# One-core six-layer pipeline: mapped queries over four PSUM banks, new engine orders, setup split by first use, a third down-weight buffer

## What was changed

- The four groups of `a_qp` alternate between the banks psS, psW (c = 0) and psC's two (c = 1), and run by heads first. A group waits for the evictions of the group two before it. In exchange the first of them that writes psC waits for the routing of the tile four behind, and `c_xt` waits until psC is emptied.
- Each engine's list of stages is a new one.
- The constants are loaded in order of first use: `x` of tile 0, the two raw feed-forward weights, then the identity, `wq` and `wkT`, then the context of tile 0, then all the rest. VectorE quantises the weights right after the first norm; the small products and copies of setup (`late`) come after the first pass through each list.
- The zero rows of `expert_in` are written in passes 1 and 2 by DRAM to DRAM copies from the sync queue, not at the start from ScalarE's queue.
- The widened down-weights `ex_w2f` have three buffers, and the widened up-weights wait for the up product of the expert two before, not for its down product.

```diff
@@ -146,35 +143,35 @@
 
 
 TENSOR_ORDER = listed("""
-    1:a_z.5 3:d_tr.4 3:d_tr.5 1:a_tr.6 4:c_wo 2:f_up 3:d_av.2 1:a_z.6 3:d_s.3 1:a_tr.7 4:m_xt 1:a_z.7 4:m_gu
-    1:a_v 3:d_tr.6 3:d_tr.7 2:f_ht 1:a_y 2:f_down 0:a_xt 4:m_out 0:a_q 3:d_av.3 0:a_qp.0.0 3:d_r 0:a_qp.0.1
-    0:a_qp.1.0 3:d_o 0:a_qp.1.1 1:b_xt 0:a_s.0 1:b_qkv 2:d_xt 3:c_xt 0:a_s.1 2:d_g 3:c_qkv 2:d_s.0 0:a_tr.0
-    1:b_qkt 0:a_s.2 0:a_z.0 1:b_s 2:d_tr.0 2:d_tr.1 3:c_s 0:a_tr.1 0:a_s.3 0:a_z.1 2:d_av.0 1:b_tr 2:d_s.1
-    0:a_tr.2 0:a_s.4 1:b_av 0:a_z.2 1:b_aot 2:d_tr.2 2:d_tr.3 0:a_tr.3 0:a_s.5 1:b_wo 0:a_z.3 2:d_av.1 3:c_tr
-    0:a_tr.4 2:d_s.2 0:a_s.6 0:a_z.4 3:c_av 0:a_tr.5 0:a_s.7 1:f_xt 3:c_aot
+    2:f_xt 1:a_z.4 4:c_av 3:d_tr.4 1:a_tr.5 1:a_s.7 4:c_aot 1:a_z.5 3:d_tr.5 2:f_up 1:a_tr.6 4:c_wo 3:d_av.2
+    1:a_z.6 3:d_s.3 4:m_xt 1:a_tr.7 1:a_z.7 4:m_gu 1:a_v 3:d_tr.6 2:f_ht 3:d_tr.7 1:a_y 2:f_down 4:m_out
+    3:d_av.3 0:a_xt 3:d_r 0:a_q 3:d_o 1:b_xt 0:a_qp.0.0 0:a_qp.1.0 0:a_qp.0.1 0:a_qp.1.1 0:a_s.0 1:b_qkv 3:c_xt
+    0:a_s.1 2:d_xt 3:c_qkv 2:d_g 1:b_qkt 0:a_tr.0 0:a_s.2 2:d_s.0 0:a_z.0 1:b_s 0:a_tr.1 0:a_s.3 2:d_tr.0
+    2:d_tr.1 3:c_s 2:d_av.0 0:a_z.1 1:b_tr 2:d_s.1 0:a_tr.2 1:b_av 0:a_s.4 1:b_aot 0:a_z.2 2:d_tr.2 2:d_tr.3
...
-        ex_w13f, ex_w2f = late.cut(2, DC, 2 * EI), late.cut(2, D)
+        ex_w13f, ex_w2f = late.cut(2, DC, 2 * EI), late.cut(3, D)
...
+        mapped_ps = Signal(sem("mapped_ps"), 4)
+        mapped_even, mapped_odd = Signal(sem("mapped_even"), 4), Signal(sem("mapped_odd"), 4)
+        mapped_banks = [[psS[:], psW[:]], [psC[:, 0], psC[:, 1]]]
...
+            load_x(Tile(0))
+            for dst, src in raw_loads:
+                sp.dma_start(dst, src).then_inc(s_raw, 16)
+            for dst, src in first:
+                sp.dma_start(dst, src).then_inc(s_first, 16)
+            load_context(Tile(0))
             for dst, src in once:
                 sp.dma_start(dst, src).then_inc(s_once, 16)
...
+                if 1 <= t.c <= 2:
+                    for n in range(E // 2 * (t.c - 1), E // 2 * t.c):
+                        sp.dma_start(expert_in[bass.ts(n, CAP), :], a["c_zero_rows"]).then_inc(s_zero, 16)
...
-            pe.wait_ge(s_once, 16 * len(once))
-            pe.wait_ge(s_diag, 16 * len(diag_loads))
-            pe.wait_ge(s_setup_pool, 9)
+            pe.wait_ge(s_setup_pool, 8)
             pe.wait_ge(s_setup_dve, 2)
-            mm(psW[:, 0:2], ones[:], wsum[:], True, True)
-            mm(psW[:, P:2 * P], diag[:, 0, :], diag[:, 1, :], True, True).then_inc(s_setup_pe, 1)
-            for c in range(DC):
-                ins = mm(psS[:, c * D:(c + 1) * D], diag[:, 2, :], woT_x[:, c, :], True, True)
-            ins.then_inc(s_setup_pe, 1)
-            pe.wait_ge(s_setup_dve, 14)
-            pe.wait_ge(s_setup_act, 3)
+            mm(psD[:, 0, 0:2], ones[:], wsum[:], True, True).then_inc(s_setup_pe, 1)
+
+            def late():
+                pe.wait_ge(s_once, 16 * len(once))
+                pe.wait_ge(s_diag, 16 * len(diag_loads))
+                mm(psD[:, 1, 0:P], diag[:, 0, :], diag[:, 1, :], True, True).then_inc(s_setup_pe, 1)
+                for c in range(DC):
+                    ins = mm(psD[:, 0, c * D:(c + 1) * D], diag[:, 2, :], woT_x[:, c, :], True, True)
+                ins.then_inc(s_setup_pe, 1)
...
             def a_qp(t, c, g):
-                n = 2 * c + g
-                pe.wait_ge(front.sem, front.at(t, f"qk{n - 1}" if n else "qT"))
+                n = 2 * g + c
+                if n == 0:
+                    pe.wait_ge(front.sem, front.at(t, "qT"))
+                if n == 1 and t.back(4).exists:
+                    pe.wait_ge(route.sem, route.at(t.back(4), "hot_pos"))
+                if n >= 2:
+                    pe.wait_ge(mapped_even.sem, mapped_even.at(t, n - 2))
+                    pe.wait_ge(mapped_odd.sem, mapped_odd.at(t, n - 2))
                 for j in range(4):
                     for half in range(2):
                         rows = slice(DH * half, DH * half + DH)
-                        ins = mm(psSW[half][:, j * P:(j + 1) * P], wkT[rows, 4 * g + j, c * P:(c + 1) * P],
+                        ins = mm(mapped_banks[c][half][:, j * P:(j + 1) * P], wkT[rows, 4 * g + j, c * P:(c + 1) * P],
                                  qT[rows, 4 * g + j, :], True, True)
-                ins.then_inc(front.sem, 1)
+                ins.then_inc(mapped_ps.sem, 1)
 
             def a_s(t, u):
                 b, quarter = divmod(u, 4)
                 if u == 0:
-                    pe.wait_ge(front.sem, front.at(t, "qk3"))
+                    pe.wait_ge(mapped_even.sem, mapped_even.at(t, 2))
+                    pe.wait_ge(mapped_odd.sem, mapped_odd.at(t, 1))
                     pe.wait_ge(in_cx[t.par], t.landed(3))
+                if u == 2:
+                    pe.wait_ge(mapped_even.sem, mapped_even.at(t, 3))
+                    pe.wait_ge(mapped_odd.sem, mapped_odd.at(t, 3))
                 if u >= 1:
                     pe.wait_ge(exp_done.sem, exp_done.at(t, u - 1))
...
             def c_xt(t):
+                if t.c + 3 < TILES:
+                    pe.wait_ge(mapped_even.sem, mapped_even.at(t.back(-3), 3))
+                    pe.wait_ge(mapped_odd.sem, mapped_odd.at(t.back(-3), 3))
...
+            def quantise_weights():
+                dve.wait_ge(s_raw, 16 * len(raw_loads))
+                for k in range(2):
+                    dve.tensor_reduce(wsum[:, k:k + 1], raw[:, k * DC * FF:(k + 1) * DC * FF], AX.X, ALU.add,
+                                      apply_absolute_value=True).then_inc(s_setup_dve, 1)
+                dve.wait_ge(s_setup_pe, 1)
+                dve.tensor_scalar(wmean[:], psD[:, 0, 0:2], 1.0 / (D * FF), EPS, ALU.mult, ALU.max).then_inc(s_setup_dve, 1)
+                dve.wait_ge(s_setup_dve, 3)
+                dve.reciprocal(wscale[:], wmean[:]).then_inc(s_setup_dve, 1)
+                dve.tensor_scalar(wdeq[:], wmean[:], 1.0 / 127.0, None, ALU.mult).then_inc(s_setup_dve, 1)
+                n = 5
+                for k, out in enumerate((up_w, down_w)):
+                    w = raw[:, k * DC * FF:(k + 1) * DC * FF]
+                    dve.wait_ge(s_setup_dve, n)
+                    dve.tensor_scalar(w, w, wscale[:, k:k + 1], -1.0, ALU.mult, ALU.max).then_inc(s_setup_dve, 1)
+                    dve.wait_ge(s_setup_dve, n + 1)
+                    dve.tensor_scalar(w, w, 1.0, MAGIC, ALU.min, ALU.add).then_inc(s_setup_dve, 1)
+                    dve.wait_ge(s_setup_dve, n + 2)
+                    dve.tensor_scalar(out[:].rearrange("p c n -> p (c n)"), w, -MAGIC, None, ALU.add).then_inc(s_setup_dve, 1)
+                    n += 3
+
+            def late():
+                dve.wait_ge(s_setup_pe, 3)
+                dve.tensor_scalar(gx[:], psD[:, 1, 0:P], -(D ** -0.5), None, ALU.mult)
+                dve.tensor_copy(vo[:].rearrange("p c n -> p (c n)"), psD[:, 0, :])
+                dve.tensor_copy(identb[:], ident[:])
+                dve.tensor_copy(beforeb[:], before).then_inc(s_setup_dve, 3)
...
+            def a_nx(t):
+                a_norm(t)
+                if t.c == 0:
+                    quantise_weights()
...
             def expert_weights(e):
                 p = e.par
                 dve.wait_ge(ex_w_in[p], 16 * 3 * (e.c // 2 + 1))
+                if e.back(3).exists:
+                    dve.wait_ge(ex_down_ps.sem, ex_down_ps.at(e.back(3), 0))
+                dve.tensor_copy(ex_w2f[:, e.c % 3, :], ex_w2[:, p, :])
                 if e.back(2).exists:
-                    dve.wait_ge(ex_down_ps.sem, ex_down_ps.at(e.back(2), 0))
-                dve.tensor_copy(ex_w2f[:, p, :], ex_w2[:, p, :])
+                    dve.wait_ge(ex_up_ps.sem, ex_up_ps.at(e.back(2), 0))
                 dve.tensor_copy(ex_w13f[:, p], ex_w13[:, p]).then_inc(ex_weights.sem, 1)
```

More of the change, by code:

```diff
@@ L59, with __init__ @@
 class Tile:
-    def __init__(self, c, i=None):
-        self.c, self.i = c, i
-        self.par = c % 2
+    def __init__(self, c):
+        self.c, self.par = c, c % 2
     def back(self, n):
-        return Tile(self.c - n, self.i)
+        return Tile(self.c - n)
     @property
     def exists(self):
-        return self.i is not None or self.c >= 0
+        return self.c >= 0
     def count(self, per_tile, k):
-        v = self.c * per_tile + k
-        return v if self.i is None else self.i * (2 * per_tile) + v
+        return self.c * per_tile + k
     def loads(self):
-        v = 16 * (self.c // 2 + 1)
-        return v if self.i is None else self.i * 16 + v
+        return 16 * (self.c // 2 + 1)
     def landed(self, n):
-        return self.loads() * n if self.i is None else self.i * (16 * n) + 16 * n * (self.c // 2 + 1)
+        return self.loads() * n
     def row(self):
-        return self.c if self.i is None else self.i * 2 + self.c
+        return self.c
 class Chain:
@@ L118 @@
 NORM = ["stats", "mean", "var", "rstd", "xn", "xnT_ps", "xnT"]
```

(129 more changed lines are left out.)

20 lines of the change are left out of this document (10 added, 10 removed).

## The computation

```python
x = x + xattn0(_layernorm(x), ctx)      # 16 heads of 64 against 256 context rows of width 256
x = x + attn0(_layernorm(x))            # 16 heads of 16, rotary positions
x = x + ffn0(_layernorm(x))             # RMS norm, quantised 256 -> 1024 -> 256
x = x + xattn1(ctx, ctx, _layernorm(x), mask)   # 16 heads of 16, masked, one 16x16 weight for all heads
x = x + attn1(_layernorm(x))            # 16 heads of 16, ALiBi bias
x = x + moe1(_layernorm(x))             # 32 experts, top 4, capacity 256, plus a shared expert

def xattn0(x, context):
    q = (x @ Wq).reshape(B, N, 16, 64)
    k = (context @ Wk).reshape(B, M, 16, 64)
    v = (context @ Wv).reshape(B, M, 16, 64)
    attn = softmax(einsum('bihd,bjhd->bhij', q, k) * 64 ** -0.5, axis=-1)
    return einsum('bhij,bjhd->bihd', attn, v).reshape(B, N, 1024) @ Wo

def weight_quant(w):                    # ffn0: needs the mean of |w| over the whole weight first
    scale = 1.0 / clip(mean(abs(w)), 1e-5, None)
    return clip(round(w * scale), -1, 1) / scale
```

## Where the time went without the edit

| what | value |
|---|---|
| median of 3 runs | 3209.44 us (3208.49 to 3218.01) |
| the profiled execution, its own time | 3207.88 us |
| its span | 3205.8 us, mean granted clock 0.968 |
| TensorE (PE) busy | 2865.0 us, 89% |
| VectorE (DVE) busy | 1933.7 us, 60% |
| ScalarE (ACT) busy | 1793.8 us, 56% |
| GpSimd (POOL) busy | 671.8 us, 21% |
| chain of waits, by engine | PE 81%, DVE 9%, ACT 3% |
| PE busy from 400 to 2491 us | 2044.01 of 2091 us |
| PE busy from 3012 to 3158 us (experts) | 105.38 of 146 us |
| DMA engines in slice 1 of 40 (0 to 80 us) | 0.8 busy, 290 GB/s |
| DMA engines in slice 39 of 40 (3046 to 3126 us) | 0.8 busy, 151 GB/s |

### Its profile

How to read it: one execution, slowest core, us unless ns; L and a number is a source line. 1 busy time by engine, 2 the same in 40 slices (tenths; PEclk the granted TensorE clock), 3 DMA queues, 4 the chain that set the end, 5 groups by cost and what they waited for, 6 DMA issues and landing times.

```text
span 3205.8 us, 59792 instructions
## 1 busy us (share of the span) xinstructions
PE 2865.0 (89%) x23432; PEld 2305.0 (72%) x23432; DVE 1933.7 (60%) x5751; ACT 1793.8 (56%) x4740; POOL 671.8 (21%) x749
## 2 busy tenths in 40 slices
PE   1789999999999999999999999999999999966573
PEld 1567778777777777787777777777777877744352
DVE  2245666666666666666666666666666666653474
ACT  0346666666666666666666666666666666632131
POOL 0001211122222222222111122222222221131363
PEclk9999999999999999999999999999999999975797
DMA  8101110111111111111100111111111110000487
GB/s 290 45 19 45 44 36 21 37 38 36 36 36 37 36 36 35 35 35 35 31 12 28 35 35 34 35 35 35 34 35 34 34 34 16 19 26 2 83 151 210
DMA packets 163721, 151.53 MB, mean 47 GB/s; under 512 B 46281, under 2 KB 156039, under 8 KB 163152
## 3 DMA queue, kind: packets, MB, share of 16 engines
q1 hardware_dynamic: 140528, 122.95, 12.6%
q0 software_dynamic: 19456, 12.19, 2.7%
q10 hardware_dynamic: 3456, 12.58, 1.0%
HBM read 118.72 MB, written 46.86 MB: 52 GB/s over the span
## 4 chain that ended last, share of the span: by engine, by line
PE 81%; DVE 9%; ACT 3%; issue 2%; SPq 2%; POOL 1%; DMA 1%; POOLq 0%; DVEq 0%
PE psS L611 21%; PE psW L611 21%; PE psC L611 11%; PE psB L611 9%; PE psD L611 7%; PE psD L842 4%; PE psW L680 4%; DVE qk L1669 2%; DVE qk L1321 1%; ACT hid L1058 1%; PE psC L732 1%; PE psB L732 1%; SPq L501 1%; DVE prTA L1316 1%; DMA cxT<-out_odd 1%
## 5 line engine op out<-in xcount | busy, mean ns | idle before, releaser
L611 PE MATMUL psW<-prTA,cx 128*128 128x256 f32 x2048 | 493.9, 384 | 16.7 <-ACT prTA L952 16.7
L611 PE MATMUL psS<-cxT,qk 128*128 128x256 f32 x2048 | 492.3, 383 | 15.6 <-DVE qk L1321 13.7
L611 PEld LDWEIGHTS psW<-prTA,cx 128*128 128x128 f32 x2048 | 378.8, 190 | 78.6 <-ACT prTA L952 24.9
L611 PEld LDWEIGHTS psS<-cxT,qk 128*128 128x128 f32 x2048 | 369.7, 190 | 73.8 <-DVE qk L1321 21.4
L1326 DVE TENSOR_REDUCE smA<-psS 128x2 f32<-128x512 f32 x256 | 176.7, 690 | 293.8 <-PE psS L611 293.8
L981 ACT ACTIVATE prA<-psS,smA 128x256 f32<-128x256 f32 x512 | 237.2, 468 | 206.6 <-DVE smA L1326 203.1
L1178 POOL TENSOR_TENSOR stB<-stB,neg_half 128x1 f32<-128x1 f32 x128 | 71.1, 555 | 1331.0 <-DVE stB L1301 1063.5
L1081 ACT ACTIVATE prD<-prD,smD 128x256 f32<-128x256 f32 x512 | 253.1, 500 | 9.5 <-DVE smD L1514 9.1
L1514 DVE CUSTOM_DVE_ANT_0 prD<-psD,mask_add 128x256 f32<-128x256 f32 x512 | 190.4, 419 | 110.8 <-issue 110.7
L988 ACT ACTIVATE prA<-prA,smA 128x256 f32<-128x256 f32 x512 | 231.9, 509 | 0.2 <-DVE smA L1331 0.2
L952 ACT ACTIVATE prTA<-psW 128x512 f32<-128x512 f32 x256 | 154.1, 602 | 132.3 <-PE psW L680 132.3
(11 more groups left out here) (266 smaller groups left out, 6118.9 us busy)
## 6 DMA issues: line engine op xcount, KB each, us to landing
cx<-in_ctx SPq DMA_DIRECT2D x32, 512.0 KB, 5.7
cxT<-in_ctxT SPq DMA_DIRECT2D x64, 256.0 KB, 6.3
cxD<-in_ctx SPq DMA_DIRECT2D x32, 512.0 KB
cxTD<-in_ctxT SPq DMA_DIRECT2D x64, 256.0 KB
expert_in<-hid ACTq DMA_DIRECT2D x16, 512.0 KB, 5.3
mask<-in_mask SPq DMA_DIRECT2D x64, 128.0 KB, 2.7
qk<-expert_in SPq DMA_DIRECT2D x32, 256.0 KB, 3.8
cx<-in_L_ffn_W SPq DMA_DIRECT2D x96, 64.0 KB, 2.1
```

Source lines behind the costliest of these rows:

```text
L611: return pe.matmul(out, lhsT, rhs, start=first, stop=last, **kw)
```

## Timing with the edit

The kernel now needs 4.1% less time.

The kernel after takes 3078.45 us (median, 3075.71 to 3081.21) against 3209.57 us before (four runs of each): a ratio of 0.9586, with a 95% interval of 0.9567 to 0.9605, so 131 us less.

What follows compares the result with a forecast made beforehand. TensorE was taken to bound the pipeline. Minus 40 us there, minus 38 us at the start and minus 16 us in the experts sum to minus 94 us, 3115 us; the forecast was 3117 us, range 3080 to 3158 us.

Steps and rivals of the forecast that it cites:

- the start: Setup: only the raw weights stand before quantising, first scores start near 43 us instead of 82, minus 38 us.
- the tiles: Pipeline, bounded by TensorE: its wait for the mapped queries' evictions goes, 1.3 us off each of 31 tiles, minus 40 us.
- the experts: Expert stage: VectorE's 1.29 us wait goes, the period falls from 4.82 to near 4.3 us, minus 16 us.
- new order lists: Pipeline: the wait for the turned probabilities, 0.5 us a tile, may be kept or moved by new orders.
- the time up to the end of quantising: Start: with only about 2 MB of raw weights at 290 GB/s ahead of it, quantising ends near 30 us.
- the gap from quantising to the scores: Start: quantising ends near 30 us, queries' projection runs beside it, first scores start near 43 us.
- the adds into the output: Expert stage: these adds should hold the period near 4.3 us once VectorE's wait is gone.
- The DMA engines' share of 0.8: Expert stage: DMA engines are busy for 0.8 of each period, a reason the period stays near 4.3 us.
- The rival: Pipeline: first attention holds psC, last attention starts later, TensorE waits 4 us a tile; 3283 us in all; slower 0.04.

## Review

### Why the prediction was right in direction and 39 us too high

**The main cause.** The kernel became 131 us shorter because the change removes waits that set the end in three stages: at the start everything behind quantising waited for setup loads, in the tiles TensorE waited for the evictions of the mapped queries, and in the experts VectorE waited 1.29 us for the down product before it widened the next weights. Two of the three were worth more than forecast. With the four banks put alone into the kernel before, it takes 3160.49 us instead of 3208.39 (ratio 0.985). With the raw feed-forward weights loaded last again, the kernel after takes 3112.05 us instead of 3078.45; with two buffers for the widened down-weights and their old wait again, 3110.56 us. By the two traces the start gives 53.7 us, the 31 tiles behind the first 48.5 us and the experts 29.8 us, less 5.6 us in drain and final sum. The forecast had 38, 40 and 16 us. The steps that failed are the sizes of two terms, the start, 16 us too small, and the experts, 14 us too small; the tiles gave 8.5 us more than forecast, and the 5.6 us lost behind them take back most of that.

**The pipeline: right, in part by luck.** The prediction took 1.3 us off each of 31 tiles, minus 40 us, because TensorE waited 30.6 us in 24 tiles for the evictions of the mapped queries. The banks alone gave 41.0 us, and that wait is 0 with them. But over the last 28 tiles each tile shrank by 1.15 us only, with a new wait of 0.4 us for the ALiBi layer's norm; that makes 32 us. Of the rest 6.8 us lie in one tile while the pipeline fills, which ran at a mean granted clock of 0.94 of full speed before and 1.00 with the banks. The prediction had neither, so that 41.0 comes out so near to 40 is luck. That new order lists may keep or move the remaining waits held too: with the old lists in the kernel after it takes 3084.03 us, and the two intervals overlap; the traces show 8 us gained in the tiles and 7 us lost in the drain. The Trainium skill ("Perfetto Trace Analysis", Optimizing Tensor Performance, Matmuls) says that independent groups of matmuls should rotate through different PSUM banks, so that the emptying of one overlaps the next. By that rule, the trace agrees: the wait of 30.6 us is 0 with four banks.

**The start: mechanism right, size off by 16 us.** The prediction had quantising end near 30 us and the first scores start near 43, minus 38 us. Quantising ends at 22.7 us, the first scores start at 27.4 us, and tile 0's first attention ends 53.7 us earlier. Two terms failed. The first is the time up to the end of quantising, 7 us too long: the raw weights landed at 9.3 us, 7.7 us after the queue came to the second of their two loads, close to the 7.2 us that the text's own 2 MB at 290 GB/s give, and the sums and quantising took 13.3 us behind that. The second is the gap from quantising to the scores, put at 13 us although the text itself had the projection of the queries run beside quantising: 4.8 us remained. The text also read the kernel before too coarsely. It began with quantising at 55 us and didn't ask what held it. The raw weights reached VectorE at 39.4 us, mostly because their loads stood near the end of the sync queue, which issued the second of them at 31.2 us, and the order of the loads alone is worth 32.0 us. TensorE's first product, which gives quantising its scale, then waited until 52.0 us for small loads that it didn't need.

**The experts: mechanism right, size off by 14 us.** The prediction let the 1.29 us wait go but only 0.5 us of the period with it, to 4.3 us an expert, minus 16 us. The period became 3.86 us, and the stage is 29.8 us shorter. The bound that it named, the adds into the output, is real: with the rows written instead of added, ScalarE's waits for landings fall from 70.1 to 1.4 us and the period to 3.44 us. What failed is its size. The DMA engines' share of 0.8 was read as if they couldn't be filled further; in the kernel after they are busy for 0.94 of the stretch from 2912 to 3032 us and move 170 GB/s there, where before they were busy for 0.79 and moved 141. The period of 4.82 us less the idle 1.29 us already gave VectorE's own work, about 3.5 us, and the measured period lies nearer to that than to 4.3. The Trainium skill ("DMA: Bandwidth & Descriptors", Anatomy of one DMA) gives a transfer issued by GpSimd about 2.0 us and its bytes at 436 GB/s; for a block of 128 rows of 1 KB that is an estimate of 2.3 us. The last plain block here took 2.42 us, which agrees, and the last add 3.64 us, so the page's figure doesn't carry over to adds.

**The rival.** The strongest way to a slower kernel was that the last attention, kept off its banks, makes TensorE wait 4 us a tile. With the banks alone one new wait appeared in that layer, for the ALiBi layer's norm, and it is 10.5 us in 24 tiles: 0.4 us each, a tenth of it. Whether holding the banks causes it, or only that TensorE gets there sooner, is not shown.

**Left open.** The 22 us of the start that aren't the loads' order were not tried apart by single edits. The traces, set against the kernel that loads the raw weights last, put 10.7 us of them between quantising and the first group of mapped queries, where the kernel before still had the norm and the projection to do, 8.1 us ahead of TensorE's first product, where the small loads were late, 3.7 us in the four groups with their banks and 2.3 us ahead of quantising; the raw weights' landing 2.0 us sooner in the kernel before takes some of it back. Why the clock fell in one tile of the kernel before is open too.

### What to carry to other kernels

A list of stages and the number of buffers belong together. With two banks in the new lists, where the four groups stand side by side, the kernel takes 3233.87 us, slower than where it started, while the four banks in the old lists gave most of the pipeline's gain. When a start is priced, follow the earliest operand to its first use and ask of each wait on "everything" what that engine needs at that moment. When a wait goes, price what remains by each engine's work in one period (about 3.5 us here) and test the next bound, rather than hold back a part of the gain because some resource looks busy.

### What the runs showed of the hardware

An add into rows in memory lands later than a write of the same rows: 3.64 us against 2.42 us for the last block of the stage, and 3.7 to 5.2 us for adds amid the stage's other traffic. It also occupies the DMA engines for longer: the same 12.19 MB of GpSimd's transfers took 19456 packets and 2.8% of the engines' span with adds, 13312 packets and 1.4% with writes. The issuing of a load can be slowed while another queue issues large writes: in the kernel before the last 8 of the 24 small loads took 8.50 us to issue, while 8 like them took 3.66 us just before; ScalarE's queue was issuing 14 writes of 512 KB from 40.22 to 58.72 us. With the banks alone, where those writes remain, the last 8 took 7.69 us. With no such writes, in the kernel after and in the one that loads the raw weights last, all three eights took 3.7 to 3.9 us.
